# Rotary context keys on GpSimd, rows of ones by DMA, and a new interleaving, in an eight-core two-layer decoder kernel

## The edit

ScalarE copies the raw keys from PSUM to SBUF (R1) ahead of the values. GpSimd rotates them from there and splits them into the three parts, as steps of the context stream; the scaling of the mixer's output weights becomes steps of a fourth stream, which on the other engines holds the feature map. The rows of ones are written by two DMAs from a tile of ones instead of a GpSimd fill. VectorE keeps the rotation of the queries and their first part. All four strings of digits are new. On TensorE the step that transposes the feature map's softmax now stands sixteen steps behind the one that makes its scores, among the maxima of the first tile.

```diff
-    pool=("012111000010011001101"),)
+    pool=("2222233331322220111000010101001101"))
...
-            streams = [parts(0, *STREAM), parts(1, *STREAM), parts(None, "context", "feature_map")]
+            streams = [parts(0, *STREAM), parts(1, *STREAM), parts(None, "context"), parts(None, "weights", "feature_map")]
...
+            sp.wait_ge(s_fill, FILLS)
+            for r in range(2):
+                sp.dma_start(b.KST[XROWS + r:XROWS + r + 1, :, :].rearrange("r h t -> r (h t)"),
+                             onesb[0:XH * T // P, :]).then_inc(key_ones, 16)
...
+                    nc.scalar.copy(b.R1[i], K.bank(("kv", i))[:, 0:D]).then_inc(*K.step("scalar", ("k", i), frees=("kv", i)))
...
-                        pe.wait_ge(*K.ready("vector", ("k_parts", i)))
+                        pe.wait_ge(*K.ready("pool", ("k_parts", i)))
...
-                            pe.wait_ge(*K.ready("pool", "k_ones"))
+                            pe.wait_ge(key_ones, 32)
...
-                    dve.wait_ge(s_sin, 2)
-                    dve.wait_ge(*K.ready("scalar", ("v", i)))
-                    yield from rotated(K.bank(("kv", i))[:, 0:D], i, 1, ("kv", i), ("k_parts", i))
...
+            def context():
+
+                for i in range(NT):
+                    yield
+                    pool.wait_ge(s_sin, 2)
+                    pool.wait_ge(*K.ready("scalar", ("k", i)))
+                    sin, cos = (sincos[:, 1, i, c:c + 4].unsqueeze(1).unsqueeze(3).broadcast_to([P, XH, 4, 2])
+                                for c in (0, 4))
+                    for t, c in ((b.RS[i], sin), (b.RC[i], cos)):
+                        nc.gpsimd.tensor_tensor(shaped(t, (XH, 4, 2)), shaped(b.R1[i], (XH, 4, 2)), c,
+                                                ALU.mult).then_inc(*K.step("pool"))
+                    after_last()
+                    qs, qc, o = (shaped(t, (P, 2)) for t in (b.RS[i], b.RC[i], b.QR[i]))
+                    nc.gpsimd.tensor_tensor(o[:, :, 0], qc[:, :, 0], qs[:, :, 1], ALU.subtract).then_inc(*K.step("pool"))
+                    nc.gpsimd.tensor_tensor(o[:, :, 1], qs[:, :, 0], qc[:, :, 1], ALU.add).then_inc(*K.step("pool"))
+                    rest = shaped(b.QR[i], (XH, XD))
+                    for n in range(PARTS3):
+                        yield
+                        part = b.QS[i][:, :, 0:PARTS3 * PARTS3 * XD].rearrange("p h (r d) -> p h r d", d=XD)[
+                            :, :, n::PARTS3, :]
+                        after_last()
+                        nc.gpsimd.tensor_copy(part, rest.unsqueeze(2).broadcast_to([P, XH, PARTS3, XD])).then_inc(
+                            *K.step("pool", ("k_parts", i) if n == PARTS3 - 1 else None))
+                        if n < PARTS3 - 1:
+                            less = shaped(b.R1[i], (XH, XD))
+                            after_last()
+                            nc.gpsimd.tensor_tensor(less, rest, part[:, :, 0, :], ALU.subtract).then_inc(*K.step("pool"))
+                            rest = less
...
-                after_last()
-                nc.gpsimd.memset(b.KST[XROWS:XK, :, :], 1.0).then_inc(*K.step("pool", "k_ones"))
```

More of the change, by code:

```diff
@@ L83 @@
 WEAVE = dict(
[L84 to L90, removed]
-    pool=("012111000010011001101"),)
+    tensor=("111221100101110110230220020210122011101000013002113230000000000000300000110100101100111000000111"
+            "10011010000000111100000011001011111011011111101111111101111001010101000011111101111000011111"),
+    vector=("231111100001101111220000010111210000111000001100132130000000000000000000011111111111111110111100"
+            "010100101001011111011011"),
+    scalar=("101111102120101110200002210110201101030031233000003011100100000010000001000000111111110111111111"
+            "0011010010011111110000110111"),
+    pool=("2222233331322220111000010101001101"))
 WARM = dict(start=12, fT=5, fr=3, aT=1, aq=2, aek=2, aem=1, aoF=4, tT=4,
@@ L343, in build @@
         expert_loaded = [sem(f"expert_loaded{k}") for k in range(SLOTS)]
+        key_ones = sem("key_ones")
         s_ident = sem("ident_made")
@@ L352, in build @@
         CONSTS = 4
+        FILLS_EARLY, FILLS = 3, 9
         block = ctx.enter_context(nc.Block())
@@ L376, in run @@
             whole(parts(None, "mamba_dt"))
-            streams = [parts(0, *STREAM), parts(1, *STREAM), parts(None, "context", "feature_map")]
+            streams = [parts(0, *STREAM), parts(1, *STREAM), parts(None, "context"), parts(None, "weights", "feature_map")]
             for k in WEAVE[engine]:
                 next(streams[int(k)], None)
-            for stream in streams[2], streams[0], streams[1]:
+            for stream in streams[2], streams[3], streams[0], streams[1]:
                 whole(stream)
@@ L565, in context @@
                     act.wait_ge(*K.ready("tensor", ("kv", i)))
+                    nc.scalar.copy(b.R1[i], K.bank(("kv", i))[:, 0:D]).then_inc(*K.step("scalar", ("k", i), frees=("kv", i)))
                     nc.scalar.copy(b.V1[:, i, :, 0:XD], shaped(K.bank(("kv", i))[:, D:2 * D], (XH, XD))).then_inc(
-                        *K.step("scalar", ("v", i)))
+                        *K.step("scalar", ("v", i), frees=("kv", i)))
                     for g in range(0, XGROUPS, 2):
@@ L1485, in mamba_out, with rotated @@
                                                      in1=b.X[:, i, :], op0=ALU.mult, op1=ALU.add), frees=("down", i))
-            def rotated(x, i, which, frees, name):
-                sin, cos = (sincos[:, which, i, c:c + 4].unsqueeze(1).unsqueeze(3).broadcast_to([P, XH, 4, 2])
+            def rotated(x, i, frees, name):
+                dve.wait_ge(s_sin, 2)
+                dve.wait_ge(*K.ready("pool", ("k_parts", i)))
+                sin, cos = (sincos[:, 0, i, c:c + 4].unsqueeze(1).unsqueeze(3).broadcast_to([P, XH, 4, 2])
                             for c in (0, 4))
@@ L1499, in rotated @@
                 chain(nc.vector.tensor_tensor(o[:, :, 1], qs[:, :, 0], qc[:, :, 1], ALU.add))
[L1500 to L1521, removed]
+                yield
+                dve.wait_ge(*K.ready("pool", "row_pad"))
+                dve.wait_ge(*K.ready("tensor", ("kT", i, XGROUPS - 1)))
+                part = b.QS[i][:, :, 0:PARTS3 * XD].rearrange("p h (r d) -> p h r d", d=XD)
+                nc.vector.tensor_copy(part, shaped(b.QR[i], (XH, XD)).unsqueeze(2).broadcast_to(
+                    [P, XH, PARTS3, XD])).then_inc(*K.step("vector", name))
             def groups_out(name, t):
@@ L1529, in context @@
                 for i in range(NT):
-                    yield
-                    dve.wait_ge(s_sin, 2)
-                    dve.wait_ge(*K.ready("scalar", ("v", i)))
-                    yield from rotated(K.bank(("kv", i))[:, 0:D], i, 1, ("kv", i), ("k_parts", i))
                     for g in range(1, XGROUPS, 2):
@@ L1554, in rot_in @@
                 dve.wait_ge(*K.ready("tensor", ("xq", i)))
-                yield from rotated(K.bank(("xq", i))[:, 0:D], i, 0, ("xq", i), ("q_first", i))
+                yield from rotated(K.bank(("xq", i))[:, 0:D], i, ("xq", i), ("q_first", i))
             def rot_max(i):
@@ L1915, in mamba_dt, with weights @@
                 paddings()
+            def weights():
                 pool.wait_ge(loaded["small"], 16)
@@ L1919, in mamba_dt @@
                 for k in range(KI):
+                    yield
                     nc.gpsimd.tensor_scalar(w_mo[:, k, :], w_mo[:, k, :], mixn[:, k:k + 1], None, ALU.mult).then_inc(
-                        *K.step("pool"))
-                K.name_last("pool", "mo_scaled")
+                        *K.step("pool", "mo_scaled" if k == KI - 1 else None))
+            def context():
+                for i in range(NT):
+                    yield
+                    pool.wait_ge(s_sin, 2)
[11 more added lines that the diff above has]
+                    for n in range(PARTS3):
+                        yield
+                        part = b.QS[i][:, :, 0:PARTS3 * PARTS3 * XD].rearrange("p h (r d) -> p h r d", d=XD)[
[8 more added lines that the diff above has]
+                            rest = less
             def mamba_out(i):
@@ L2051, in constants @@
             def constants():
-                early = 3
                 cut = ((le, 1.0), (gt, 1.0), (ones, 1.0), (onesb, 1.0), (below, 1.0), (lower, 1.0))
                 fill(*cut)
-                pool.wait_ge(s_fill, early + len(cut))
+                pool.wait_ge(s_fill, FILLS)
                 nc.gpsimd.affine_select(out=le[:, :], in_=le[:, :], compare_op=ALU.is_ge, fill=0.0, base=0,
@@ L2075, in paddings @@
                         *K.step("pool", "row_pad" if i else None))
-                after_last()
-                nc.gpsimd.memset(b.KST[XROWS:XK, :, :], 1.0).then_inc(*K.step("pool", "k_ones"))
-                after_last()
             fill((ident, 0.0), (pw, -0.5), (identb, 0.0))
-            pool.wait_ge(s_fill, 3)
+            pool.wait_ge(s_fill, FILLS_EARLY)
```

(2 more changed lines are left out.)

## The computation

```python
x = x + _L0_attn_ref(_layernorm(x), ...)   # Mamba-like mixer, then a gated MLP
x = x + _L0_xattn_ref(_layernorm(x), ctx_1024, pos, pos, Wq, Wkv, Wout, bout)
...
# _L0_xattn_ref: 32 heads of 8, 256 queries, 256 keys
q = (x @ Wq).reshape(b, n, 32, 8)
k, v = jnp.split(ctx @ Wkv, 2, axis=-1)
q = apply_axial_rope(q, pos_map)      # x1*cos - x2*sin, x1*sin + x2*cos on pairs
k = apply_axial_rope(k, ctx_pos_map)
logits = jnp.einsum('bqhd,bkhd->bhqk', q, k) * scale
attn = jnp.einsum('bhqk,bkhd->bqhd', softmax(logits), v)
return attn @ Wout + bout
```

## The kernel as it stood

| | |
|---|---|
| time, median of 3 runs | 275.19 us (272.93 to 275.5) |
| span of the profiled execution, slowest core | 273.3 us (cores: 268.6 to 273.3) |
| TensorE busy | 237.0 us (87%) |
| VectorE busy | 190.2 us (70%) |
| ScalarE busy | 101.2 us (37%) |
| GpSimd busy | 63.2 us (23%) |
| weights by DMA | 24.28 MB in all, the first run of transfers ends near 32 us |

### Its profile

How to read it: one execution, slowest core, us unless ns; L and a number is a source line. 1 busy time by engine, 2 the same in 40 slices (tenths; PEclk the granted TensorE clock), 3 DMA queues, 4 the chain that set the end, 5 groups by cost and what they waited for, 6 DMA issues and landing times.

```text
span 273.3 us, 6108 instructions; the slowest of 8 cores (268.6 to 273.3 us)
## 1 busy us (share of the span) xinstructions
PE 237.0 (87%) x2295; PEld 190.9 (70%) x2295; DVE 190.2 (70%) x522; ACT 101.2 (37%) x233; POOL 63.2 (23%) x99
## 2 busy tenths in 40 slices
PE   6699296789993888899999997989989899999994
PEld 2585193679972756677989654677768479999993
DVE  2599998934476397733677786475978449967886
ACT  2445224232122658688322264443453022112220
POOL 2359910040029000000120424463331000000000
PEclk9669869999998699999999998567999999889999
DMA  6899500000000001800000004554795002770000
GB/s 167 242 280 286 176 0 1 2 0 2 0 1 1 2 1 47 326 4 2 0 2 1 1 2 160 188 180 169 218 299 186 0 1 92 238 248 5 0 2 19
DMA packets 6717, 24.28 MB, mean 89 GB/s; under 512 B 1184, under 2 KB 1440, under 8 KB 6176
## 3 DMA queue, kind: packets, MB, share of 16 engines
q1 hardware_dynamic: 6400, 22.40, 25.5%
q10 hardware_dynamic: 288, 1.49, 1.9%
HBM read 23.70 MB, written 0.13 MB: 87 GB/s over the span
## 4 chain that ended last, share of the span: by engine, by line
PE 66%; DVE 19%; issue 4%; ACT 2%; POOL 2%; DMA 2%; SPq 2%; POOLq 0%; ACTq 0%; DVEq 0%
PE psum L795 60%; DVE area L1564 4%; DVE area L1514 3%; PE psum L927 2%; PE psum L811 2%; POOL small_work L1893 2%; DMA X<-in_x_dram 1%; DVE H L1856 1%; ACT area L712 1%; SPq L455 1%; DMA area<-area 1%; SPq L441 1%; DVE small_work L1317 1%; PE psum L1039 1%; DVE area L1520 1%
## 5 line engine op out<-in xcount | busy, mean ns | idle before, releaser
L795 PE MATMUL psum<-area 128*64 128x65 f32 (+7 forms) x1248 | 98.2, 272 | 4.1 <-DVE area L1433 1.4
L795 PEld LDWEIGHTS psum<-area 128*64 128x64 f32 (+5 forms) x1248 | 82.0, 148 | 17.1 <-issue 4.5
L1893 POOL TENSOR_TENSOR small_work<-small_work,pw 128x1 f32<-128x1 f32 (+1 forms) x16 | 9.3, 579 | 114.2 <-DVE small_work L1319 89.5
L1564 DVE TENSOR_REDUCE area<-psum 128x2 f32<-128x512 f32 x32 | 19.8, 675 | 6.7 <-PE psum L795 6.7
L771 ACT ACTIVATE area<-psum 128x128 f32<-128x128 f32 x34 | 9.4, 278 | 36.0 <-PE psum L795 33.8
L622 ACT ACTIVATE area<-psum 128x512 f32<-128x512 f32 x32 | 17.3, 599 | 4.6 <-PE psum L795 4.5
L1724 DVE TENSOR_REDUCE area<-psum 128x2 f32<-128x512 f32 x24 | 15.0, 681 | 4.4 <-PE psum L795 4.4
L927 PE MATMUL psum<-identb,area 128*96 128x128 bf16 x128 | 11.9, 255 | 6.5 <-DVE area L1514 6.3
L712 ACT ACTIVATE area<-psum 128x512 f32<-128x512 f32 x24 | 12.6, 598 | 11.2 <-PE psum L795 11.2
L927 PEld LDWEIGHTS psum<-identb,area 128*96 128x96 bf16 x128 | 10.9, 152 | 8.1 <-DVE area L1514 6.7
L1856 DVE SCALAR_TENSOR_TENSOR H<-psum,area,H 128x256 f32<-128x256 f32 x32 | 15.5, 484 | 1.2
(11 more groups left out here) (279 smaller groups left out, 385.1 us busy)
## 6 DMA issues: line engine op xcount, KB each, us to landing
area<-in_experts_dram SPq DMA_DIRECT2D x31, 384.0 KB, 4.0
w_mamba<-in_mamba_dram SPq DMA_DIRECT2D x1, 2816.0 KB, 14.2
w_mamba<-in_mom_dram SPq DMA_DIRECT2D x1, 2440.0 KB, 11.3
w_fexp<-in_fexp_dram SPq DMA_DIRECT2D x1, 2056.0 KB, 22.1
w_w_in<-in_w_in_dram ACTq DMA_DIRECT2D x1, 1288.0 KB, 8.3
w_w_in<-in_experts_dram SPq DMA_DIRECT2D x3, 384.0 KB, 5.3
w_ctx<-in_ctx_dram SPq DMA_DIRECT2D x1, 512.0 KB, 4.2
w_rot<-in_rot_dram SPq DMA_DIRECT2D x1, 512.0 KB, 15.2
```

Source lines behind the costliest of these rows:

```text
L795: return nc.tensor.matmul(out, lhsT, rhs, start=first, stop=last)
L1564: nc.vector.tensor_reduce(b.MX[:, i, h:h + 2], shaped(K.bank(("xs", i, g, p)), (2, T)), AX.X, ALU.max).then_inc(*K.step("vector", ("x_max" ...
L1893: nc.gpsimd.tensor_tensor(out, base, pw[:, 0:out.shape[-1]], ALU.pow).then_inc(*K.step("pool", name))
```

## Forecast, written ahead of the run

The prediction took VectorE to set the pace where the change acts, from 24 to 53 us. Sum: 275.2 - 8 (VectorE's relief) - 2.5 (the transposes) + 0.5 (the later stages), some 265 us, range 260 to 271.

## Measured

Run time went down by 3.2%.

| | before | after |
|---|---|---|
| time, median (range) | 274.78 us (272.93 to 275.5, 4 runs) | 265.69 us (264.12 to 268.19, 4 runs) |
| ratio, 95% interval | | 0.9677 (0.9622 to 0.9731) |
| profiled execution, slowest core | 273.3 us | 264.2 us |
| VectorE busy | 190.2 us | 178.2 us |
| GpSimd busy | 63.2 us | 69.4 us |

A forecast was written before the change was run, and what follows sets the result against it.

The forecast's parts named there:

- VectorE's relief: Key rotation and split leave VectorE between 24 and 53 us: 13 us of work removed, counted as 8 us gained.
- the stalled copy: VectorE's first key copy takes 4.99 us against 0.56, by SBUF contention with GpSimd's fill; 4.4 us are stall.
- the transposes: Feature map's transposes, moved behind the first maxima, no longer hold TensorE 3.95 us before query transposes at 88 us: 2.5 us gained.
- the later stages: Stages behind 104 us left alone, losing 1 us at most to worse interleaving; 0.5 us added in the sum.
- GpSimd's set: Nine GpSimd operations per key tile, 0.6 to 0.8 us each, about 6.3 a set; ends near 30 and 41 us.
- The slow rival: GpSimd at twice its price, sets ending near 50 us, mixer output 4 us late: 278 us; slower by over 1%: 0.03.

## Afterwards

### Why the prediction was right in its sum and wrong in one of its terms

**The main cause.** Two small parts of the change make the whole gain that these runs can show: the two rows of ones come by DMA and no longer by a GpSimd fill, and the four transposes of the feature map's softmax no longer stand ahead of the query transposes. The keys' move to GpSimd with its new order of steps, which is most of the code, adds nothing that reaches the end. With the rows of ones by DMA alone, and all else as before, the kernel took 269.41 us (0.9807 of before). With that and the feature map's four transposes moved behind the first row maxima, keys still on VectorE and all else in the old order, it took 0.9682 of before; the whole change takes 0.9677. The intervals leave room for some 2.4 us to either side of that equality. Two other readings say the same: the changed kernel with those transposes put back took 269.35 us, and the kernel with the ones by DMA alone 269.41 on the same chip; and the last row maximum comes at 106.3 us in the changed kernel, at 105.5 with ones and transposes alone.

**The time.** The forecast was 265 us, range 260 to 271; measured 265.69. That it came so near is in part luck, as its errors cancelled for the most part. It took off 8 us for VectorE's relief, the stalled copy in it, and 2.5 for the transposes, and gave back 0.5 for the later stages. By the ratios the ones by DMA gave 5.3 us and the transposes some 3.4 more in the old order (3.9 when put back in the changed kernel). The relief beyond the stalled copy gave nothing in the end.

**The stalled copy: right.** The forecast read the 4.99 us of VectorE's first key copy as contention with GpSimd's fill of 6.92 us beside it. With the rows of ones by DMA and no fill the same copy took 0.63 us. The Trainium skill's "SBUF — State Buffer", under "Who interferes with whom", calls the port pair that VectorE and GpSimd share an exclusive lock. The trace agrees: the copy ends 0.4 us behind the fill (30.86 and 30.44 us), having begun 2.35 us after it. The same section of the Trainium skill says that a Vector instruction with two SBUF inputs is not held by a GpSimd instruction that only writes; here too the trace agrees, as the additions of the rotation took 0.28 us beside the fill as elsewhere.

**Relief of VectorE: the step that failed.** The forecast counted 13 us of work taken off VectorE "of a stretch of 29 us (24 to 53) in which VectorE hardly rests", 4.4 of them the stalled copy, and priced the whole as one sum, worth 8 us. The last gated product of the mixer did come 7.3 us earlier (53.5 to 46.2 us, medians over the cores), so the size was nearly right. But 5.7 us of it (53.5 to 47.8) come with the ones by DMA alone. The other 8.6 us of VectorE's work, taken away, gave 1.6 us at this point, and nothing in the end. Three things took it.

- GpSimd's set takes 6.8 to 7.1 us, near the forecast's 6.3, but VectorE's takes some 4.3 without the stall, and the second set can't start before its projection: it ran from 39.7 to 46.8 us, not up to 41. With the keys on GpSimd and all steps in the old order, TensorE's first key transposes wait 2.45 to 3.37 us, against 1.51 to 1.68 with the keys on VectorE and the ones by DMA, and the kernel took 271.3 us, against 269.41. In the changed kernel the first key transposes wait for nothing, and those of the second tile stand behind the first output product and wait 0.60 us.
- VectorE's own work is slower beside GpSimd's set. Its gated products multiply two SBUF operands; they take 1.15 and 0.90 us on the cores of the changed kernel, 0.69 each on every core before and with the ones by DMA alone. Before and after:

```profile
52.35 0.69 DVE L1453 TENSOR_TENSOR area<-area 128x512 f32<-128x512 f32 x1
```
```profile
42.27 1.15 DVE L1460 TENSOR_TENSOR area<-area 128x512 f32<-128x512 f32 x1
```

- The new order is slower in the stage of the maxima, from the first row maximum to the last, and this took the most. The changed kernel takes 26.2 us (80.1 to 106.3), the one with only ones and transposes changed 22.6 (82.9 to 105.5). So a lead of 2.8 us had become a lag of 0.8. In the old order 21 of 24 cores took 22.1 or 22.2 us for this stage (the kernel before, the ones by DMA alone, the keys on GpSimd in the old order; two of the other three stood still for 2.4 and 2.6 us at the full clock, which stays open). In the new order all 24 cores of three kernels took 24.9 to 27.2 us: the changed one, and those with the fill or the transposes put back. The one core of the changed kernel that kept its clock took 24.9, so the order itself costs 2.8 us, and the clock another 1.7 on a core of 26.6. No run has the new order ahead of the maxima and the old one in them, so whether the lead of 2.8 us can be kept is not known.

How this looks on one core (core 4 in both kernels), by windows of 6 us (busy time of PE, PEld, DVE, ACT and POOL with instructions, then the granted clock, DMA share and GB/s). After the change:

```profile
84.00:90.00 6.00, 5.17 (x57) 3.58 (x55) 6.00 (x12) 3.79 (x6) 0.00 (x0) 1.00 0.01 2
90.00:96.00 6.00, 4.02 (x34) 2.98 (x35) 4.41 (x9) 3.00 (x7) 0.00 (x0) 0.70 0.01 2
96.00:102.00 6.00, 6.00 (x85) 4.36 (x77) 3.88 (x7) 2.96 (x7) 0.00 (x0) 0.73 0.96 315
```

With ones and transposes alone, the same core:

```profile
90.00:96.00 6.00, 5.05 (x57) 3.31 (x59) 6.00 (x13) 4.49 (x10) 0.00 (x0) 1.00 0.01 2
96.00:102.00 6.00, 5.95 (x109) 4.32 (x104) 4.37 (x9) 3.92 (x8) 0.00 (x0) 1.00 0.81 290
```

After the change TensorE's clock is granted at 0.70 and 0.73 in two windows, where it also has small waits of 0.64 and 1.34 us; the timeline has 48 short matmuls there that take 6.03 us:

```profile
90.91 0.27 PE L999 MATMUL psum<-ident,area 128*8 128x128 f32 x1 [0.64 <-DVE area L1551]
92.52 6.03 PE L802 MATMUL psum<-area 96*128 96x256 bf16 x48 [1.34 <-ACT area L581]
```

On core 1, which kept its clock, the same 48 are done in 3.94 us, but the waits are there too, and one more. Their sum is 2.58 us; on the core shown with ones and transposes alone no wait from 84 to 108 us is over 0.53. That fits the 2.8 us of the order, but was not tested by itself:

```profile
90.04 0.27 PE L999 MATMUL psum<-ident,area 128*8 128x128 f32 x1 [0.64 <-DVE area L1551]
91.65 1.71 PE L802 MATMUL psum<-area 96*128 96x256 bf16 x22 [1.34 <-ACT area L581]
93.96 1.63 PE L802 MATMUL psum<-area 128*32 128x128 f32 x26 [0.60 <-DVE area L1551]
```

Seven of the eight cores of the changed kernel have this dip, begun between 89.9 and 94.8 us, near the middle of the stage. With ones and transposes alone no core has one there; three have one earlier, near its start, and take 22.7 to 23.5 us.

**The transposes: right in mechanism, mis-sized.** The forecast took 2.5 us for the query transposes' earlier start. Putting the feature map's transposes back in the changed kernel cost 3.7 us of time and 4.3 us at the first maximum. The term left out is the clock: behind 3.89 us of idleness the 32 query transposes took 3.62 us, against 1.99 in the changed kernel. The trace of the kernel before had it already, behind 3.95 us:

```profile
88.90 3.62 PE L927 MATMUL psum<-identb,area 128*96 128x128 bf16 x32
```

**The later stages: mis-sized.** The forecast allowed 1 us at most for worse interleaving behind 104 us, and put 0.5 in its sum. In the stage of the maxima, most of which lies ahead of that, 3.6 us went back (26.2 against 22.6 us).

**The slow rival.** The forecast's way to 278 us was GpSimd at twice its price, with key transposes that hold the mixer's output back by 4 us. In the changed kernel GpSimd's copies took 0.82 us on every core and its other steps of the set 0.51 to 1.00, near the forecast's 0.6 to 0.8. In the old order one copy of the second set took 1.69 to 1.75 us on every core, and the key transposes did hold the output back, by 2.70 us on the three slowest cores and by 0.54 to 0.56 on the rest.

**The profiles overstate the gain.** The cores' median spans are 272.0 and 259.6 us, 12.4 apart, where the times are 9.1 apart. In the last stage, where nothing changed, the first to the last gate of the experts takes 44.2 to 45.2 us before and 41.6 after: the granted clock over 212 to 260 us was 0.92 to 0.94 in the one profile and 0.98 to 1.00 in the other. This is not the change's doing: the four other kernels on one chip take 41.6 us there on every core, the two on another chip 43.9 to 44.2. Against that, the slowest core of after was granted the halved clock, 0.50, in the whole of 176 to 192 us, where six others had 0.91 to 0.99; so the slowest core gained less than the median one. What stays open is why that dip is longer on some cores than on others.

### What to carry to other kernels

When one row is ten times as long as its like, price it apart from the work that it belongs to: take its neighbour on the other engine away first, before moving the work itself. Moving work to an idle engine pays only if the fixed order of the engine that consumes it is moved with it, and even then a relief of the engine that looks busiest may be worth nothing. Count the matmuls behind a long TensorE gap at half speed too: here the 32 transposes behind 3.9 to 4.3 us of idleness took 3.1 to 3.6 us on all 32 cores of four kernels, where without it they took 1.99. And follow a gain through the next stage: a lead of 2.8 us at the first row maximum was a lag of 0.8 us at the last.

### What the runs showed of the hardware

- A GpSimd fill that writes two partitions of 8192 bf16 takes 6.92 us and holds a VectorE copy from f32 to bf16 for as long as it runs: 4.99 to 5.14 us on the eight cores, against 0.63 to 0.77 without the fill. It does not hold VectorE's additions of two SBUF operands (0.28 us beside it), nor its steps that read PSUM (0.75 us for two).
- GpSimd's rotation and split of a key tile, which read SBUF, slow VectorE's products of two SBUF operands from 0.69 to 1.15 and 0.90 us.
- The two DMAs of 16 KB that replace the fill are issued at 12.8 and 13.4 us, behind the weights, and landed 20.6 us after. Nothing needs them until the first product of turned keys with all 98 rows, just ahead of the first exponential at 93.3 us (median), so they cost nothing.
- In a stage of many short matmuls, with TensorE busy 5.17 of 6 us and then waits of 0.64 and 1.34 us, the clock was granted at 0.70 over the 6 us with these waits on one core. Another core with the same order and the same waits kept 1.00 throughout.
- Behind a wait of 3.35 to 3.37 us, 8 transposes took 1.09 us on four cores and 0.65 on a fifth of the same execution (keys on GpSimd, old order).
